# Cross-attention and ternary FFN: query high parts stored once, a reordered DMA queue, and Wo loaded in mid-loop

## What was changed

The queries' scratch no longer has two copies of the high part. It holds the high part, the low part, four zero rows for the shift, the five bias rows, and bias rows once more in its last seven rows, so that it has 80 rows. A batch's queries are now gathered by two reads: rows 0 to 31 into partitions 0 to 31, and rows 0 to 79 into partitions 32 to 111. The products still read partitions 0 to 104. The waits on the stores' counts change with it. In the queue, the second batch's queries and key stores are issued ahead of the third batch's context, and the fourth batch's context is issued after the second batch's key loads. The late tensors are placed in another order, so that Wo lands where x_sb and xn_sb were, and its load is issued after batch 16's iteration in place of after the last. ScalarE splits its high part in the slot before the last, VectorE the low part in the last slot as before.

```diff
--- before.py
+++ after.py
@@ -85,8 +85,10 @@
 
     x_tok = x.rearrange("b s d -> (b s) d")
     out_tok = out.rearrange("b s d -> (b s) d")
+    Q_ZERO = 2 * DH
+    Q_ROWS = 80
     k_d = nc.dram_tensor("k_scratch", [B, ROWS, GROUPS * KP], F32).ap()
-    q_d = nc.dram_tensor("q_scratch", [B, ROWS, GROUPS * QCOL], F32).ap()
+    q_d = nc.dram_tensor("q_scratch", [B, Q_ROWS, GROUPS * QCOL], F32).ap()
     q_add_s = nc.dram_tensor("q_add_scratch", [2 + AUG, H, S], F32).ap()
 
     with ExitStack() as whole:
@@ -198,12 +200,12 @@
         def ffn(name, shape, dt):
             return late.enter_context(nc.sbuf_tensor(name, shape, dt))
 
+        x1_sb = ffn("x1_sb", [P, 4, D], F32)
+        wo_raw = x1_sb
+        xm_sb = ffn("xm_sb", [P, D], F32)
+        wo_lo = ffn("wo_lo", [P, HPG, D], F32R)
         wo_hi = ffn("wo_hi", [P, HPG, D], F32R)
-        wo_lo = ffn("wo_lo", [P, HPG, D], F32R)
-        at_hi = ffn("at_hi", [P, 2, HPG, P], F32R)
-        at_lo = ffn("at_lo", [P, 2, HPG, P], F32R)
         xr_sb = ffn("xr_sb", [P, 2, D], F32)
-        xm_sb = ffn("xm_sb", [P, D], F32)
         x_round = ffn("x_round", [P, D], F32)
         xq_sb = ffn("xq_sb", [P, D], BF16)
         xq_t = ffn("xq_t", [P, DB, P], BF16)
@@ -219,8 +221,8 @@
         h_sb = ffn("h_sb", [P, 2, F], F32)
         hw_sb = ffn("hw_sb", [P, F], F32)
         gap = ffn("gap", [P, P + 8], F32)
-        x1_sb = ffn("x1_sb", [P, 4, D], F32)
-        wo_raw = x1_sb
+        at_hi = ffn("at_hi", [P, 2, HPG, P], F32R)
+        at_lo = ffn("at_lo", [P, 2, HPG, P], F32R)
         silu_sb = ffn("silu_sb", [P, 2, 512], F32)
         hq_sb = ffn("hq_sb", [P, F], BF16)
         hq_t = ffn("hq_t", [P, FB, P], BF16)
@@ -260,6 +262,7 @@
         PUTS = HPG
         LEAD = 5
         XR = 6
+        Q_AUG = Q_ZERO + HPG
         AUG_DMAS = AUG + 1
         SPLITS = DB + 2
 
@@ -326,7 +329,7 @@
                          ).then_inc(s["q_add_out"], 16)
             for i in range(3):
                 load_x(i)
-            sp.dma_start(q_d[:, SHIFT_AT:AUG_AT, :].rearrange("b a (g q) -> b (a g) q", g=GROUPS),
+            sp.dma_start(q_d[:, Q_ZERO:Q_AUG, :].rearrange("b a (g q) -> b (a g) q", g=GROUPS),
                          ctx_sb[96:P, 0, 2, 0:QCOL].unsqueeze(1).broadcast_to([B, HPG * GROUPS, QCOL])
                          ).then_inc(s["zero_out"], 16)
             sp.wait_ge(s["zero_out"], 16)
@@ -340,15 +343,16 @@
             def store_q(g):
                 sp.wait_ge(s["qh_saved"], HPG * (g + 1))
                 sp.wait_ge(s["ql_saved"], HPG * (g + 1))
-                for a, part in enumerate((q_hi, q_hi, q_lo)):
+                for a, part in enumerate((q_hi, q_lo)):
                     sp.dma_start(q_d[g * QG:(g + 1) * QG, a * DH:(a + 1) * DH, :].rearrange("b d (g q) -> (d g) b q", g=GROUPS),
                                  part[:, g % 2, :, :, :].rearrange("p b h q -> p b (h q)").bitcast(F32)
                                  ).then_inc(s[f"qd_in{g % 2}"], 16)
 
             sp.wait_ge(s["q_add_out"], 16)
-            sp.dma_start(q_d[:, AUG_AT:ROWS, :].rearrange("b a q -> b (a q)"),
-                         q_add_s.rearrange("a h q -> (a h q)").unsqueeze(0)
-                         .broadcast_to([B, (2 + AUG) * GROUPS * QCOL])).then_inc(s["q_add_in"], 16)
+            for at, many in ((Q_AUG, 2 + AUG), (Q_AUG + 2 + AUG, 2 + AUG), (Q_ROWS - 2, 2)):
+                sp.dma_start(q_d[:, at:at + many, :].rearrange("b a q -> b (a q)"),
+                             q_add_s[0:many].rearrange("a h q -> (a h q)").unsqueeze(0)
+                             .broadcast_to([B, many * GROUPS * QCOL])).then_inc(s["q_add_in"], 16)
             for i in range(3, XR + 2):
                 load_x(i)
             for j in range(B):
@@ -360,10 +364,11 @@
             def load_queries(b, h):
                 g = b // QG
                 if h == 0:
-                    sp.wait_ge(s[f"qd_in{g % 2}"], 48 * (g // 2 + 1))
+                    sp.wait_ge(s[f"qd_in{g % 2}"], 32 * (g // 2 + 1))
                 after(sp, s["st_ready"], exps_before(b - 2, h, NT))
-                sp.dma_start(q_st[0:ROWS, b % 2, 2 * h:2 * h + 2, :].rearrange("p g q -> p (g q)").bitcast(F32),
-                             q_d[b, :, 2 * h * QCOL:2 * (h + 1) * QCOL]).then_inc(s[f"qk_in{h}{b % 2}"], 16)
+                for at, many in ((0, DH), (DH, Q_ROWS)):
+                    sp.dma_start(q_st[at:at + many, b % 2, 2 * h:2 * h + 2, :].rearrange("p g q -> p (g q)").bitcast(F32),
+                                 q_d[b, 0:many, 2 * h * QCOL:2 * (h + 1) * QCOL]).then_inc(s[f"qk_in{h}{b % 2}"], 16)
 
             def store_keys(b):
                 for a, (part, ready) in enumerate(((k_hi, "kh_saved"), (k_lo, "kl_saved"), (k_hi, "kh_saved"))):
@@ -381,7 +386,7 @@
             sp.wait_ge(s["split_hi"], SPLITS)
             sp.wait_ge(s["split_lo"], SPLITS)
             sp.wait_ge(s["aug_in"], 16 * AUG_DMAS)
-            sp.wait_ge(s["q_add_in"], 16)
+            sp.wait_ge(s["q_add_in"], 48)
             load_queries(0, 0)
             load_queries(0, 1)
             store_keys(0)
@@ -389,24 +394,27 @@
             load_keys(0, 0)
             load_keys(0, 1)
             store_q(NG - 1)
-            load_ctx(2)
             sp.wait_ge(s["xn_ready"], B)
             for b in range(B):
-                if b + 3 < B:
+                if 0 < b < B - 3:
                     load_ctx(b + 3)
                 if b + 1 < B:
                     load_queries(b + 1, 0)
                     store_keys(b + 1)
+                    if b == 0:
+                        load_ctx(2)
                     load_keys(b + 1, 0)
                     load_queries(b + 1, 1)
                     load_keys(b + 1, 1)
-
-
-            sp.wait_ge(s["q_ready"], B)
+                if b == 0:
+                    load_ctx(3)
+                if b == B // 2:
+                    sp.wait_ge(s["xt_ready"], B)
+                    for g in range(GROUPS):
+                        rows = wo[g * HPG * DH:(g + 1) * HPG * DH, :].rearrange("(c d) n -> d c n", d=DH)
+                        sp.dma_start(wo_raw[DH * g:DH * (g + 1), :, :], rows).then_inc(s["f_wo_in"], 16)
+
             sp.wait_ge(s["v_ready"], B)
-            for g in range(GROUPS):
-                rows = wo[g * HPG * DH:(g + 1) * HPG * DH, :].rearrange("(c d) n -> d c n", d=DH)
-                sp.dma_start(wo_raw[DH * g:DH * (g + 1), :, :], rows).then_inc(s["f_wo_in"], 16)
 
             def load_tile(i):
                 after(sp, s["f_x1ok"], i - 1)
@@ -557,7 +565,7 @@
                 if b >= B:
                     return
                 if r == 0:
-                    pe.wait_ge(s[f"qk_in{h}{b % 2}"], 32 * (b // 2 + 1))
+                    pe.wait_ge(s[f"qk_in{h}{b % 2}"], 48 * (b // 2 + 1))
                 after(pe, s["max_done"], steps_before(b, h, r))
                 for g in (2 * h, 2 * h + 1):
                     last = nc.tensor.matmul(sq_bank[0:S, g % 2, 0:KP], q_st[0:ROWS, b % 2, g, r * S:(r + 1) * S],
@@ -869,7 +877,7 @@
                 g, h = j // QG, j % QG
                 act.wait_ge(s["q_ready"], j + 1)
                 if h == 0:
-                    after(act, s[f"qd_in{g % 2}"], 48 * (g // 2))
+                    after(act, s[f"qd_in{g % 2}"], 32 * (g // 2))
                 nc.scalar.activation(q_hi[:, g % 2, :, h, :],
                                      banks[:, h, 0:QG * S].rearrange("p (b q) -> p b q", b=QG), ACT.Copy,
                                      scale=SCALE).then_inc(s["qh_saved"], 1)
@@ -948,7 +956,7 @@
                 put_shift(b - 1, 1)
                 exponentials(b - 1, 0, 2)
                 save_keys(b + 1)
-                if b == B - 1:
+                if b == B - 2:
                     split_wo()
                 exponentials(b - 1, 1, 0)
                 save_out(b - 2)
@@ -992,6 +1000,7 @@
                 lead_in(j - B + 9)
             def split_wo():
                 act.wait_ge(s["f_wo_in"], 16 * GROUPS)
+                act.wait_ge(s["ctxt_ready"], DB * B)
                 for c in range(HPG):
                     nc.scalar.copy(wo_hi[:, c, :], wo_raw[:, c, :]).then_inc(s["f_woh"], 1)
 
@@ -1118,7 +1127,7 @@
                 inverse_deviation(i)
             nc.gpsimd.memset(neg_max[:], 0.0).then_inc(s["pool_init"], 1)
             for par in range(2):
-                pool.wait_ge(s[f"qd_in{par}"], 48 * NG // 2)
+                pool.wait_ge(s[f"qd_in{par}"], 32 * NG // 2)
             pool.wait_ge(s["pool_init"], 3)
             nc.gpsimd.memset(probs[96:P, 2, :], 0.0).then_inc(s["pool_init"], 1)
             pool.wait_ge(s["pool_init"], 4)
@@ -1452,6 +1461,7 @@
 
             def split_wo(c):
                 dve.wait_ge(s["f_woh"], c + 1)
+                dve.wait_ge(s["v_ready"], B)
                 nc.vector.tensor_tensor(wo_lo[:, c, :], wo_raw[:, c, :], wo_hi[:, c, :].bitcast(F32), ALU.subtract
                                         ).then_inc(s["f_wol"], 1)
 
```

## What the kernel has to compute

```python
def reference(x, ctx_2048, mask_BxS2_bf1, Wq, Wk, Wv, Wo, w_gate, w_up, w_down, ln_weight):
    ...
    def _L0_xattn_ref(query, key, value, mask, Wq, Wk, Wv, Wo):
        ...
        Q = (query @ Wq).reshape(b, q_len, G, Hpg, dh)
        K = (key @ Wk).reshape(b, kv_len, G, dh)
        V = (value @ Wv).reshape(b, kv_len, G, dh)
        Q = Q / math.sqrt(dh)
        scores = jnp.einsum('bqghd,bkgd->bghqk', Q, K)
        rel = jnp.arange(kv_len)[None, :] - jnp.arange(q_len)[:, None]
        m = _alibi_slopes(N_Q_HEADS).reshape(1, G, Hpg, 1, 1)
        scores = scores + m * rel[None, None, None]
        scores = jnp.where(mask[:, None, None, None, :], scores, neg)
        w = jax.nn.softmax(scores, axis=-1)
        out = jnp.einsum('bghqk,bkgd->bqghd', w, V)
        return out.reshape(b, q_len, G * Hpg * dh) @ Wo
    ...
    # _L0_ffn_ref: bit_linear quantises rows to 8 bits and weights to -1, 0, 1
        h = jax.nn.silu(bit_linear(x, w_gate)) * bit_linear(x, w_up)
        h = rms_norm(h, ln_weight)
        return bit_linear(h, w_down)
    x = x + _L0_xattn_ref(_layernorm(x, axis=-1), ctx_2048, ctx_2048, mask_BxS2_bf1, Wq, Wk, Wv, Wo)
    x = x + _L0_ffn_ref(_layernorm(x, axis=-1), w_gate, w_up, w_down, ln_weight)
    return x
```

## Where the time went without the edit

| | |
|---|---|
| time, median of 3 runs | 1098.56 us (1097.71 to 1098.65) |
| the profiled execution's own time | 1097.94 us |
| its span | 1096.2 us |
| TensorE matmul busy | 991.3 us (90%) |
| VectorE busy | 848.2 us (77%) |
| ScalarE busy | 741.6 us (68%) |
| GpSimd busy | 528.3 us (48%) |
| SyncE's DMA queue | 141.68 MB, 39.8% of 16 engines |
| chain that ended last | PE 76%, DMA 7%, SPq 5%, issue 4%, ACT 4%, DVE 4% |

### Its profile

How to read it: one execution, slowest core, us unless ns; L and a number is a source line. 1 busy time by engine, 2 the same in 40 slices (tenths; PEclk the granted TensorE clock), 3 DMA queues, 4 the chain that set the end, 5 groups by cost and what they waited for, 6 DMA issues and landing times.

```text
span 1096.2 us, 17961 instructions
## 1 busy us (share of the span) xinstructions
PE 991.3 (90%) x6038; PEld 680.3 (62%) x6038; DVE 848.2 (77%) x1396; ACT 741.6 (68%) x1292; POOL 528.3 (48%) x635
## 2 busy tenths in 40 slices
PE   2654998799999999999999999769999999999997
PEld 2443998676777677767777777335555555555553
DVE  3537675357878888888888887768999899988996
ACT  3657555257767677777777777546777777777775
POOL 0003232025445544455445544656777676776663
PEclk9766999979999999999999999899999999999999
DMA  8841488765555555555555553410100111111100
GB/s 314 266 170 32 164 302 269 266 189 166 166 178 159 164 168 173 168 168 169 158 174 171 162 164 118 99 58 15 43 32 30 39 39 39 39 39 40 39 30 30
DMA packets 75865, 142.82 MB, mean 130 GB/s; under 512 B 7486, under 2 KB 34878, under 8 KB 75614
## 3 DMA queue, kind: packets, MB, share of 16 engines
q1 hardware_dynamic: 75774, 141.68, 39.8%
HBM read 95.12 MB, written 47.55 MB: 130 GB/s over the span
## 4 chain that ended last, share of the span: by engine, by line
PE 76%; DMA 7%; SPq 5%; issue 4%; ACT 4%; DVE 4%; POOL 1%; ACTq 0%; POOLq 0%; DVEq 0%
PE banks L709 15%; PE banks L524 10%; PE banks L563 8%; PE banks L761 7%; PE banks L600 7%; PE banks L587 6%; PE banks L692 6%; PE banks L517 4%; DMA x_sb<-in_x_dram 3%; PE banks L492 3%; PE banks L612 2%; PE banks L752 2%; PE banks L551 1%; ACT v_t L902 1%; PE banks L450 1%
## 5 line engine op out<-in xcount | busy, mean ns | idle before, releaser
L1379 DVE TENSOR_REDUCE neg_max<-banks 100x2 f32<-100x724 f32 x256 | 234.0, 914 | 105.6 <-PE banks L563 102.5
L1130 POOL TENSOR_TENSOR psum<-probs 128x800 f32<-128x800 f32 x64 | 122.2, 1910 | 247.2 <-PE banks L612 228.0
L923 ACT ACTIVATE probs<-banks 128x800 f32<-128x800 f32 (+1 forms) x192 | 161.4, 841 | 75.3 <-PE banks L587 74.6
L1179 POOL TENSOR_TENSOR hw_sb<-h_sb,lnw_sb 128x512 f32<-128x512 f32 x100 | 141.5, 1437 | 39.9 <-DVE h_sb L1512 39.9
L563 PE MATMUL banks<-k_st,q_st 105*100 105x362 f32 x512 | 142.2, 359 | 5.3 <-DVE neg_max L1379 2.8
L1137 POOL TENSOR_TENSOR psum<-psum,probs 128x800 f32<-128x800 f32 x64 | 121.3, 1896 | 12.1 <-ACT probs L923 3.9
L563 PEld LDWEIGHTS banks<-k_st,q_st 105*100 105x100 f32 x512 | 73.6, 169 | 56.5 <-DVE neg_max L1379 31.6
L587 PE MATMUL banks<-q_st,k_st 105*128 105x400 f32 (+1 forms) x384 | 103.0, 350 | 5.8 <-ACT probs L923 5.8
L709 PE MATMUL banks<-gate_t,xq_t 128*128 128x512 bf16 x400 | 96.7, 385 | 3.9 <-DVE rden L1388 2.6
L709 PE MATMUL banks<-up_t,xq_t 128*128 128x512 bf16 x400 | 99.6, 383 | 0.0
L1388 DVE RECIPROCAL rden<-banks 128x100 f32<-128x100 f32 x128 | 97.9, 769 | 0.0
(11 more groups left out here) (157 smaller groups left out, 2215.4 us busy)
## 6 DMA issues: line engine op xcount, KB each, us to landing
q_st<-q_scratch SPq DMA_DIRECT2D x64, 328.1 KB, 3.2
k_st<-k_scratch SPq DMA_DIRECT2D x64, 297.0 KB, 3.6
ctx_sb<-in_ctx_dram SPq DMA_DIRECT2D x64, 256.0 KB, 2.9
q_scratch<-q_hi SPq DMA_DIRECT2D x16, 800.0 KB, 4.9
k_scratch<-k_hi SPq DMA_DIRECT2D x64, 181.0 KB, 2.7
ctx_sb<-in_ctx_dram SPq DMA_DIRECT2D x32, 210.0 KB, 3.4
q_scratch<-q_lo SPq DMA_DIRECT2D x8, 800.0 KB, 7.9
xr_sb<-in_x_dram SPq DMA_DIRECT2D x25, 256.0 KB, 2.8
```

What stands on the lines that cost most here:

```text
L923: nc.scalar.activation(probs[0:k, t, 2 * h * QCOL:2 * (h + 1) * QCOL].rearrange("p (g q) -> p g q", g=2), st_bank[0:k, :, 0:QCOL], ACT.Exp ...
L1130: nc.gpsimd.tensor_tensor(psum2[0:TILE_N[0], part], probs[0:TILE_N[0], 0, part], probs[0:TILE_N[0], 1, part], ALU.add).then_inc(s["psum_ha ...
L1179: nc.gpsimd.tensor_tensor(hw_sb[:, part], h_sb[:, i % 2, part], lnw_sb[:, part], ALU.mult).then_inc(s["f_hw"], 1)
L1379: nc.vector.tensor_reduce(neg_max[0:S, h, :, SHIFT_AT + r], sq_bank[0:S, :, 0:KP], AX_X, ALU.max, negate=True).then_inc(s["max_done"], 1)
```

## Timing with the edit

The edit saved 0.69% of the run time.

The changed kernel took 1091.71 us (median of 5 runs, 1090.61 to 1093.28) against 1098.65 us for the kernel before beside it: a ratio of 0.9931 with a 95% interval of 0.9914 to 0.9948, 6.9 us less. The profiled execution took 1092.24 us with a span of 1090.4 us (before 1097.94 and 1096.2 us).

The account below looks back on a forecast made before the run. The prediction saw three stretches bounded differently: x loads behind query stores, context and key waits, and Wo's late load with its splitting. Gains of 3 + 1 + 2.5 = 6.5 us gave 1092.0 us, range 1087.5 to 1097.0.

Parts of the forecast that it names:

- the query projection: Projection: x loads queue behind query stores; storing 1.6 MB instead of 2.4 MB gains 3 of TensorE's 3.7 us idle.
- the queue's order at the loop's start: Attention loop's start: keys no longer stand behind two contexts, so their 1.16 us wait goes, a gain of 1 us.
- the early load of Wo: Last slot: ends ScalarE's 3.28 us wait for Wo; of TensorE's 4.18 us wait, 2.5 us is kept as gain.
- the wait for the third context: Attention loop's start: TensorE's 5.36 us wait was expected to stay.
- this second limit: Last slot: VectorE's own 2.85 us of splitting, begun after only 0.30 us of idle, paces the slot next.
- matmuls that no longer run slow: Last slot: part of the 2.5 us comes from matmuls no longer slow behind the gap, 1.03 us for a pair.
- The strongest way to the other side: Attention loop: extra read or ScalarE's earlier split delays 31 slots by 0.3 us each, giving about 1101 us; slower's chance 0.05.

## Afterwards

### Why the total came out right, and which of its terms did not

The time was forecast at 1092.0 us and measured at 1091.71 us, with a sum of 3 us for the query projection, 1 us for the queue's order at the loop's start and 2.5 us for the early load of Wo. The mechanism of the first term was right and its size was less than half of the true one; the other two were worth nothing. The total was right by luck, because those errors cancelled.

**The main cause is the query projection: 108.98 us before, 102.00 us after.** With the queries' part of the change alone, the kernel took 1089.77 us against 1099.57 us (ratio 0.9911, 0.9893 to 0.9928), and the stage took 102.20 us. Loads of x stood in one queue behind three stores of 800 KB issued in a row; the first one behind each group of stores landed 7.6 to 7.7 us after its issue where the trace shows it, VectorE waited for it 1.6 to 2.6 us in each of five groups (11.7 us in all), and with it what VectorE does next in its order: the low parts of x and, late in the stage, of the first contexts, for which TensorE waits.

**It was the order in the queue, not the bytes.** With all 2.4 MB of a group kept but its three stores issued one by one between loads of x, VectorE waited for x nowhere, the stage took 102.14 us, and the kernel 1092.3 us against 1099.57 us (0.9937, 0.9914 to 0.9959). Storing the high part once gives the same stage time (102.00 us) with the stores still in a row. The likely reason is that two stores hold a load up for less than the x buffers last: the second of two landed 6.3 us after its issue, the third of three 7.9 us, and VectorE's wait for x went. This last step is argued from those times; no run varied the buffers. The Trainium skill's page "DMA: Bandwidth & Descriptors", section "Queues, rings and completion order", says that descriptors are consumed in the order of their ring on each DMA engine; by that rule a load's descriptors are taken up behind those of the stores issued ahead of it, and these runs agree.

**Why 3 us was too little.** The forecast took 3 us out of 3.7 us of waits that TensorE's list showed: 2.1 us for the low part of a context, and 1.6 us behind x. The step that failed is this sizing: it counted the listed idle time of the gaps and not what they cost the stage. That cost is read from TensorE's time between the first transposes of one batch of x and of the next, here called its steps. The step that holds the longest wait (2.06 us, for the context's low part) and the step behind it took 11.69 us before and 7.73 us after, 3.96 us less. Behind that wait the granted clock was 0.50 from 184 to 186 us, and matmuls of the query projection started every 0.33 us in place of 0.18 us; what is over the listed 2.06 us, 1.9 us, is put down to the clock. The Trainium skill's page "TensorE: Matmul & The Clock Gate", section "Part 1: The HAM clock gate (the "warmup" mystery)", says that the array's clock is set by how busy it has lately been, at 1.2 or 2.4 GHz; the trace agrees, with the clock down right behind the idle stretch in the kernel before and at 1.00 from 180 to 190 us in the changed one.

Four earlier steps, which hold the listed 1.6 us behind x, took 12.64 us in place of 10.28 us, 2.4 us less, at a granted clock of 1.00 throughout. Of the 7.0 us another 0.5 us lie in a step at 114 us, ahead of all these waits. It took 2.60 to 3.38 us in eight kernels, with this change or without it, so these 0.5 us need not be the change's.

**The queue's order (forecast 1 us) gave nothing.** Alone it measured 1.001 (0.9996 to 1.0024). The forecast expected the wait for the third context to stay at 5.36 us, since what is put ahead of it (0.87 MB) about equals the query store that goes (0.8 MB), and expected the keys' wait of 1.16 us to go. It became 7.02 us, and the keys' wait did go. The step that failed: the context's load is now issued only after the second batch's keys are split and stored, which the forecast named and priced at nothing, and it pays in its wait what the keys save. Counted from the loop's first maximum, its first part was issued at 1.6 us before and at 5.5 us in the changed kernel, and its last part landed at 11.9 and 13.5 us. With the old order under the shorter stores the two waits were 2.1 and 3.6 us, 5.7 us together, less than the 7.0 us of the whole change; the third context's last part landed at 8.6 us there. Whether the new order costs the whole change anything is open: with it, slots 0 and 1 took 36.26 and 34.85 us in two traces, without it 35.58 and 35.49 us, and two traces with the same code there, with three stores and the old order, differed by 1.5 us (36.51 and 38.01 us).

**Wo's early load (forecast 2.5 us) gave nothing.** The forecast priced the end of TensorE's wait for an exponential in the last slot (a slot is one pass of the attention loop). Alone it measured 1.0002 (0.9987 to 1.0017). ScalarE's wait of 3.28 us for Wo and TensorE's of 4.18 us for the exponential behind it both vanished, and TensorE waited 3.28 us (4.14 us with Wo's part alone) for a maximum, which VectorE could give only after 2.96 us of splitting Wo. The forecast named this second limit and still kept 2.5 us, which is the step that failed: in the kernel before, VectorE had started its splits after only 0.30 us of idle, so an earlier Wo could move them by little more. Counted from the slot's first maximum, they began at 7.38 us before and at 7.01 us with Wo's part alone, and the maximum behind them at 11.37 and 10.58 us; the stretch from there to the first tile of the feed-forward part shrank from 34.46 to 33.89 us, and the slot before it grew by 0.4 us. The forecast also counted on matmuls that no longer run slow. They still ran slow: with the whole change the granted clock was 0.50 for the 10 us around that wait.

That VectorE's splits set the slot's pace is shown by the run that put one ahead of the fourth maximum and one behind the sixth, in the changed kernel: TensorE's longest wait for a maximum fell from 3.3 to 0.7 us, and the stretch from the last slot's first maximum to the first tile from 34.83 to 32.05 us, below the 33.72 to 34.83 us of the three kernels with an early Wo and these splits in a row. ScalarE's splitting, moved one slot earlier, cost about 0.4 us there: slot 30 took 14.99 us in place of 14.61 us.

**The strongest way to the other side did not come.** It was that the second read of the queries, or ScalarE's splitting in the slot before the last, delays the slots by 0.3 us each. Slots 2 to 29 took 434.07 us before and 434.35 us with the change, and 434.35 to 434.36 us in three kernels that read the queries once. Only the slot with ScalarE's splitting grew, by 0.4 us.

### What to carry to other kernels

In a queue shared by big stores and small loads, look at where a load stands before cutting bytes: issuing three 800 KB stores between the loads instead of in a row gave 7.3 us with not a byte less. When a wait is to be taken out, read what the next engine in the chain was doing when it ended: where that engine had idled only 0.30 us, the end of a 4.18 us wait moved its next result by only 0.8 us, and the work of that engine is what to move. And a term of the sum must be checked by itself; here two terms of nothing and one at less than half its size added up to the right total.

### What the runs showed of the hardware that was not expected

A TensorE gap cost more than its length: 2.06 us of idle were followed by matmuls at a spacing of 0.33 us in place of 0.18 us, with a granted clock of 0.50 from 184 to 186 us, and the two steps around it took 3.96 us more than without the gap. The queue was not at its limit when x came late: it moved 293 GB/s with three stores in a row, and 314 GB/s over the same 51 us with the stores between the loads, where the same groups of loads and stores followed each other faster. And stages of the same code differed between traces by 3.4 us (up to the first x), 1.5 us (slots 0 and 1) and 2.2 us (from the first tile to the end), so that the spans of two single traces show nothing under 4 us here.
